# Latent attention: the softmax normalisation moved from ScalarE to GpSimd, and the software pipeline drawn out to ten steps

## The chip, the cores and the metric

The kernel runs on one core of a Trainium2 chip. The metric is the time of one execution on the device in microseconds (us); what is compared is the median of several executions. The engines are named as the profile names them: PE (TensorE matmuls), PEld (its weight loads), DVE (VectorE), ACT (ScalarE), POOL (GpSimd) and SP (SyncE, which here only issues DMAs). Each has its own queue of instructions and works through it in order; a semaphore wait at the head of a queue holds back everything behind it.

## The reference

Two transformer layers over 4 sequences of 256 tokens with 256 features (1024 tokens). Layer 0 is a multi-head latent attention and a mixture of experts (8 experts, 2 for each token, and a shared one); layer 1 is a 16-head attention and a ternary-weight feed-forward. Only the latent attention is touched:

```
q  = rmsnorm(x @ q_a_w.T) @ q_b_w.T          # 16 heads, 128 "nope" + 64 "rope" columns
kv = rmsnorm(ckv) @ kv_b_w.T                 # 16 heads, keys of 128, values of 128; ckv has 64 columns
q_pe, k_pe = rotary(q_pe), rotary(k_pe)
scores = einsum(query, key) * SCALE          # causal mask, per sequence 256 x 256
probs  = softmax(scores)
attn   = einsum(probs, v) ; out = attn @ o_w.T
```

## The kernel before

The kernel folds `kv_b_w` into the queries and into the output weights, so keys and values of all heads are the same 64 latent columns. Every operand of a matmul is split in a high and a low part (`three(...)` makes three matmuls of one product), which gives PE three times the matmuls, and ACT and DVE a copy (high) and a subtraction (low) for each operand.

The stage `latent_attention` handles 16 heads as 8 pairs, and in each pair 4 sequences by 2 heads, so 8 units per pair and U = 64 units `u`. One unit passes through: `scores` (PE, 6 matmuls), `mask` (DVE, two instructions, also the row minimum), `exp` (ACT, two instructions with row sums), `invert` (DVE, reciprocal of the sums), `norm` (before: ACT, two instructions, `ex` times `rs` into `pn`), `turn` (PE, 3 transposes), `probs_hi` (ACT), `probs_lo` (DVE), `context` (PE, 4 matmuls), `context_hi` (ACT), `context_lo` (DVE), `output` (PE, 6 matmuls), and for every second unit `add_out` (DVE).

Beside them run auxiliary pieces, 8 slots to a pair, which prepare the next pair: `fold_q` and `fold_v` (PE; weights folded, split by ACT and DVE) and four query projections (`PIECE`; 5 matmuls of 512 columns each). A projected piece `a` is multiplied by the rotary tables on DVE (`st`, `qt`; semaphore `scaled`), its halves are swapped by two DMAs that SP issues (`bt<-st`, line 568), added on POOL (`qt<-qt,bt`, line 876), rounded on ACT (`qh`, line 826) and subtracted on POOL (`ql`, line 879, semaphore `q_lo`). `scores` of the next pair wait for `q_lo`. POOL also splits the rotary weights (`rotary_lo`, line 860), splits half of an expert's weights in each of pairs 3 to 6 (line 887, "early"), and issues 16 indirect DMAs that scatter the tokens to their experts (line 894: 2 each at the end of pairs 1, 2, 3, 5, 6, and 3 each in pairs 4 and 7). SP, in its own order, also loads the weights of the next pair (`pk`, 832 KB) and the experts' weights (`raw`, 1 MB each).

The order of work of each engine is written out by hand: a loop over steps, in which an engine does the parts of unit `step - k`. Before, scores have k = 0, mask, exp and invert 1, norm, turn and both halves of the turned probabilities 2, context 3, its halves 3, output 4. POOL has no norm and runs through the pieces in a loop over the pairs, not over steps. The ten parts of the routing computation (`Routing.part`, lines 436 to 482, small DVE instructions between SBUF tiles) stand in DVE's queue at steps -3 to 6.

After this stage come the routed experts, the shared expert, and layer 1. Its attention (`second_attention`) is built alike, and there the normalisation is on POOL already (line 1860).

Of the kernel before, what the change touches and what calls it, by code (L numbers as in the profile page):

```python
# [484 lines left out]
SPARE = 2  # L485
# [3 lines left out]
def latent_attention(L):  # L489
# [4 lines left out]
    with ExitStack() as ctx:  # L494
        pk, pk_landed = L.pk, L.pk_landed

# [3 lines left out]
        qt = [L.within(f"qt{i}", [P, CH], F32, spare + 16 * P + CH * i) for i in range(2)]  # L500

        st = [L.within(f"st{i}", [P, CH], F32, spare + 16 * P + CH * (2 + i)) for i in range(2)]
        wvh = [L.sb(f"wvh{i}", [P, 2, D], F32R, ctx=ctx) for i in range(3)]
        wvl = [L.sb(f"wvl{i}", [P, 2, D], F32R, ctx=ctx) for i in range(3)]
        qh = [L.sb(f"qh{i}", [P, 2, T], F32R, ctx=ctx) for i in range(2)]
        ql = [L.sb(f"ql{i}", [P, 2, T], F32R, ctx=ctx) for i in range(2)]
        bt = [L.sb(f"bt{i}", [P, CH], ctx=ctx) for i in range(2)]
        sm = [L.sb(f"sm{i}", [P, 3 * P], ctx=ctx) for i in range(2)]
# [6 lines left out]
        nm = [L.sb(f"least{i}", [P, 2], ctx=ctx) for i in range(2)]  # L515
        sums = [L.sb(f"sums{i}", [P, 2], ctx=ctx) for i in range(2)]
        rs = [L.sb(f"rs{i}", [P, 2], ctx=ctx) for i in range(2)]
# [16 lines left out]
        NAUX = AUX * PAIRS  # L534
# [17 lines left out]
        with nc.Block() as block:  # L552

            @block.sync
            def _(sp):
# [28 lines left out]
            def _(pe):  # L584
                def aux(n):
                    p, i = n // AUX, n % AUX
                    if i > 1 and i not in PIECE:
                        return
                    out = x_ps[n % 2]
                    if i in (2, 3):  # L590
                        pe.wait_ge(w_lo, 2 * p + i - 1)
                    else:

                        wait(pe, scaled, 4 * p + {0: 0, 1: -1, 5: 2, 6: 1}[i])
                    w = pk
                    if i == 0:
                        pe.wait_ge(pk_landed, 16 * (p + 1))
                        for k in range(2):
                            for h in range(2):
                                c = K_NOPE + h * 2 * P + k * P  # L600
                                mm = nc.tensor.matmul(out[:, (2 * k + h) * CKV:(2 * k + h + 1) * CKV], w[:, c:c + P],
                                                      w[:, K_KB + h * CKV:K_KB + (h + 1) * CKV],
                                                      start=True, stop=True, skip_group_check=True)
                    elif i == 1:
                        for h in range(2):
                            mm = nc.tensor.matmul(out[:, h * D:(h + 1) * D], w[:, K_VB + h * P:K_VB + (h + 1) * P],
                                                  w[:, K_OW + h * D:K_OW + (h + 1) * D],
                                                  start=True, stop=True, skip_group_check=True)
                    else:
                        c, j = PIECE[i]  # L610
                        if i == 2:
                            pe.wait_ge(w_lo, 2 * p + 1)
                            pe.wait_ge(pe_lo, p + 1)
                        x, m = slice(c * CH, (c + 1) * CH), slice(j * P, (j + 1) * P)
                        wh, wl = wqh[p % 2], wql[p % 2]
                        three(nc, out[:], wh[:, 0, m], wl[:, 0, m], L.q0h[:, x], L.q0l[:, x], True, False)
                        nc.tensor.matmul(out[:], wh[:, 1, m], L.q1s[:, x], start=False, stop=False,
                                         skip_group_check=True)
                        mm = nc.tensor.matmul(out[:], wl[:, 1, m], L.q1s[:, x], start=False, stop=True,
                                              skip_group_check=True)  # L620
                    mm.then_inc(aux_done, 1)
# [34 lines left out]
                def output(u):  # L656
# [6 lines left out]
                    for r in range(2):  # L663
                        q = slice(r * P, (r + 1) * P)
                        mm = three(nc, o_ps[:, r, :], cxh[u % 2][:, q], cxl[u % 2][:, q],
                                   wvh[p % 3][:, h, :], wvl[p % 3][:, h, :], h == 0 and r == 0, h == 1 and r == 1)
# [1589 lines left out]
```

## Time and profile before

| | |
|---|---|
| median of 3 runs | 689.24 us (688.68 to 689.8) |
| the profiled execution, its own time | 685.99 us |
| its span in the profile | 684.2 us |
| mean granted PE clock | 0.948 of full |
| busy share of the span | PE 86%, DVE 72%, ACT 65%, POOL 53% |
| latent attention in it | 41.4 to about 284.5 us |

The page of the profile gives busy times of each engine over the whole span. Views by window, line and time give the rows further down: a line of the timeline has the start in us, the duration in us, engine and line, operation, the tiles written and read, and in brackets the idle time ahead of it with what ended it. A busy PE is not a PE at its peak, since the spans of its pipelined matmuls overlap; the distance between the starts of two matmuls is what one occupies.

### The profile page before, as it was taken

The numbers are of one execution on the slowest core, as the hardware profiler recorded it, in microseconds if no ns is written. First come the engines' busy times: TensorE is split into PE (matmuls) and PEld (weight loads), VectorE is DVE, ScalarE is ACT, GpSimd is POOL, SyncE is SP. The second block draws the span as 40 slices with busy tenths as digits, with TensorE's granted clock in tenths as the row PEclk, the third lists the DMA queues.
The fourth block names the chain that finished last, engine by engine and source line by source line (L and its number), as shares of the span: only waits on it lengthen the run. The fifth ranks groups of instructions, "written<-read, shape, count | busy, mean of one in ns | idle before, by whom it ended". The sixth has DMA issues, their size and how long they took to land. (4 is left out here: it accounts for less than half of the span.)

```text
span 684.2 us, 13182 instructions
## 1 busy us (share of the span) xinstructions
PE 585.6 (86%) x3766; PEld 521.1 (76%) x3766; DVE 495.4 (72%) x1549; ACT 445.7 (65%) x1240; POOL 361.8 (53%) x309
## 2 busy tenths in 40 slices
PE   3766799999999998599989897899948998889896
PEld 3655688888888897478778785688836897789886
DVE  5665877778778786586557454998854754899996
ACT  3624688887888888596445554543234863899995
POOL 0306244464555643055657666555356886675753
PEclk9668999999999999899999999999979999999999
DMA  9134222322242014145746772111008992034000
GB/s 298 70 135 131 67 93 82 119 103 90 101 136 82 25 40 155 49 156 166 272 155 190 272 263 74 40 32 31 24 1 273 115 123 60 1 47 64 17 17 17
DMA packets 45878, 71.56 MB, mean 105 GB/s; under 512 B 4336, under 2 KB 34928, under 8 KB 45296
## 3 DMA queue, kind: packets, MB, share of 16 engines
q1 hardware_dynamic: 44272, 66.53, 34.4%
q0 software_dynamic: 1536, 4.20, 1.9%
q8 instruction: 32, 0.52, 0.3%
q14 instruction: 38, 0.31, 0.2%
HBM read 51.04 MB, written 15.47 MB: 97 GB/s over the span
## 5 line engine op out<-in xcount | busy, mean ns | idle before, releaser
L1299 POOL TENSOR_TENSOR rw2l<-raw,rw2h 128x1024 fp32r<-128x1024 f32 x23 | 57.5, 2502 | 74.1 <-ACT rw2h L1216 74.1
L1860 POOL TENSOR_TENSOR pn<-ex,rs 128x384 f32<-128x384 f32 x64 | 52.8, 827 | 37.9 <-DVE rs L1795 37.9
L876 POOL TENSOR_TENSOR qt<-qt,bt 64x512 f32<-64x512 f32 x32 | 41.4, 1293 | 53.3 <-DMA bt<-st 51.9
L879 POOL TENSOR_TENSOR ql<-qt,qh 128x512 fp32r<-128x512 f32 x32 | 41.1, 1286 | 48.4 <-ACT qh L826 48.4
L184 PE MATMUL o_ps<-wvh,cxh 128*128 128x256 f32 x128 | 40.6, 317 | 21.0 <-DVE cxl L710 20.7
L184 PEld LDWEIGHTS o_ps<-wvh,cxh 128*128 128x128 f32 x128 | 24.1, 188 | 29.5 <-DVE cxl L710 29.5
L1216 ACT CAST rw2h<-raw 128x1024 fp32r<-128x1024 f32 x23 | 24.1, 1049 | 32.6 <-PE rd_ps L186 20.3
L715 DVE TENSOR_TENSOR ptl<-t_ps,pth 128x384 fp32r<-128x384 f32 x64 | 35.6, 557 | 11.6 <-ACT pth L791 9.9
L1683 PE MATMUL t_ps<-ident,pn 128*128 128x128 f32 x192 | 32.4, 278 | 8.9 <-DVE ptl L1800 8.0
L775 ACT ACTIVATE sm<-sm,least 128x128 f32<-128x128 f32 x64 | 25.7, 401 | 20.8 <-DVE least L691 20.4
L1745 ACT ACTIVATE ex<-sm,nm 128x256 f32<-128x256 f32 x64 | 33.0, 516 | 6.7 <-DVE nm L1790 6.2
L1800 DVE TENSOR_TENSOR ptl<-t_ps,pth 128x384 fp32r<-128x384 f32 x64 | 35.5, 555 | 1.4 <-ACT pth L1754 1.1
L186 PE MATMUL o_ps<-wvh,cxl 128*128 128x256 f32 x128 | 36.3, 284 | 0.0
L185 PE MATMUL o_ps<-wvl,cxh 128*128 128x256 f32 x128 | 36.1, 282 | 0.0
L1697 PE MATMUL c_ps<-pth,vz 128*128 128x256 f32 (+1 forms) x128 | 34.6, 292 | 0.0
L698 DVE RECIPROCAL rs<-sums 128x2 f32<-128x2 f32 x64 | 10.1, 158 | 33.4 <-ACT sm L777 33.4
L1408 ACT ACTIVATE sg<-g_ps 128x512 f32<-128x512 f32 x16 | 9.6, 598 | 37.5 <-PE g_ps L186 37.4
L791 ACT CAST pth<-t_ps 128x384 fp32r<-128x384 f32 x64 | 29.6, 462 | 6.6 <-PE t_ps L639 6.6
L639 PE MATMUL t_ps<-ident,pn 128*128 128x128 f32 x192 | 32.4, 279 | 1.0 <-ACT pn L785 0.9
L184 PE MATMUL rd_ps<-rw2h,ath 128*128 128x256 f32 x92 | 27.2, 295 | 6.9 <-DVE y L1270 5.9
L1754 ACT CAST pth<-t_ps 128x384 fp32r<-128x384 f32 x64 | 30.7, 480 | 3.4 <-PE t_ps L1683 1.2
L785 ACT ACTIVATE pn<-sm,rs 128x256 f32<-128x256 f32 x64 | 31.9, 498 | 0.0
(334 smaller groups left out, 2498.1 us busy)
## 6 DMA issues: line engine op xcount, KB each, us to landing
raw<-in_w SPq DMA_DIRECT2D x23, 512.0 KB, 3.8
raw<-in_w SPq DMA_DIRECT2D x8, 1024.0 KB, 5.2
pk<-in_pairs SPq DMA_DIRECT2D x8, 832.0 KB, 4.7
bt<-st SPq DMA_DIRECT2D x64, 64.0 KB, 2.0
qs<-heads SPq DMA_DIRECT2D x6, 512.0 KB, 17.5
kz<-heads SPq DMA_DIRECT2D x24, 128.0 KB, 12.6
expert_rows<-zero SPq DMA_DIRECT2D x1, 2944.0 KB, 15.4
xg<-expert_rows SPq DMA_DIRECT2D x23, 128.0 KB, 3.2
```

The costliest lines, as they stand in the source:

```text
L184: nc.tensor.matmul(out, wh, xh, start=start, stop=False, skip_group_check=True)
L185: nc.tensor.matmul(out, wh, xl, start=False, stop=False, skip_group_check=True)
L186: return nc.tensor.matmul(out, wl, xh, start=False, stop=stop, skip_group_check=True)
L639: mm = nc.tensor.transpose(t_ps[u % 2][:, i * P:(i + 1) * P], pn[u % 2][:, i * P:(i + 1) * P], L.ident[:])
L715: nc.vector.tensor_sub(ptl[u % 2][:], t_ps[u % 2][:, 0:3 * P], pth[u % 2][:]).then_inc(pt_lo, 1)
L876: nc.gpsimd.tensor_add(qt[a % 2][rows, :], qt[a % 2][rows, :], bt[b % 2][rows, :]).then_inc(q_added, 1)
L879: nc.gpsimd.tensor_sub(ql[p % 2][:, j, c * CH:(c + 1) * CH], qt[a % 2][:], qh[p % 2][:, j, c * CH:(c + 1) * CH]).then_inc(q_lo, 1)
L1299: nc.gpsimd.tensor_sub(w2l[i % 3][:], raw2[i % 3][:], w2h[i % 2][:]).then_inc(w2_lo, 1)
L1697: mm = nc.tensor.matmul(c_ps[g % 2][:, k * P:S], v, part[u % 3][:, k * S:S + k * P], start=(h % 4 == 0 and k == 0 and i == 0), stop=(h % 4 ...
L1745: nc.scalar.activation(ex[i][:, 0:S], sm[u % 2][:, 0:S], ACT.Exp, bias=nm[i][:, 0:1], accum_out=sums[i][:, 0:1])
L1800: nc.vector.tensor_sub(ptl[u % 3][:], t_ps[u % 2][:, 0:LIVE], pth[u % 3][:]).then_inc(pt_lo, 1)
L1860: nc.gpsimd.tensor_mul(pn[u % 3][:].rearrange("p (i c) -> p i c", c=P), ex[u % 4][:, 0:LIVE].rearrange("p (i c) -> p i c", c=P), rs[u % 4] ...
```

## The change

- `norm` goes from ACT (two instructions for a unit) to POOL (one instruction over 128x384, the reciprocals broadcast). The sum's reciprocal is kept three columns wide for it, so `invert` has two instructions.
- The offsets: scores 0, mask 1, exp 2, invert 3, norm 3, turn 4, both halves of the turned probabilities 5, context 6, its halves 7, output 8, add_out 9. There are four `sm`/`ex`, `least`, `sums`, `rs` and `qt` buffers in place of two. `context` waits for the low part of the context just before it.
- The pieces are laid out anew over the 8 slots (projections in slots 0, 2, 4, 6, `fold_v` in 1, `fold_q` of the next pair in 5), with their hand-overs a step or more apart: DVE scales in the step after the projection, POOL adds three steps after it, ACT and POOL split four steps after it.
- POOL now goes by steps: in each, first `norm`, then either the addition of a piece or its low part; `rotary_lo` in one step of eight; the early split at `step % 8 == 5`, the scatters at `step % 8 == 4`. The addition waits until the scatters issued so far have landed.
- The routing's parts stand at steps -11 to -2. There are 11 steps ahead of the first scores, and 10 behind the last.
- Three experts' weights (`SPARE = 3`) are loaded after the last piece, not two, since `bt` and two more `qt` lie in the space of one.

```diff
-SPARE = 2
+SPARE = 3
...
+        WV, NS = 3, 4
...
-        LEAD = 7
-        PIECE = {2: (0, 0), 3: (0, 1), 5: (1, 0), 6: (1, 1)}
+        LEAD = 8
+        HEAD = 3
+        PIECE = {0: (0, 0), 2: (0, 1), 4: (1, 0), 6: (1, 1)}
+        FOLD_V, FOLD_Q = 1, 5
+        BANK = {0: 0, 1: 1, 2: 0, 4: 1, 5: 0, 6: 1}
-        STEPS = range(-LEAD, U + 5)
+        STEPS = range(-LEAD - HEAD, U + 10)
...
 # sync
-                        wait(sp, q_added, a - 3)
+                        wait(sp, q_added, a - 1)
...
-                        if a % 4 == 1 and p + 1 < PAIRS:
+                        if a % 4 == 0 and p + 1 < PAIRS:
                             sp.wait_ge(w_lo, 2 * (p + 1))
                             sp.wait_ge(pe_lo, p + 1)
                             sp.dma_start(pk[:], L.dram["pairs"][p + 1]).then_inc(pk_landed, 16)
...
 # tensor
                 def context(u):
-                    wait(pe, cx_lo, u - 1)
+                    wait(pe, cx_lo, u)
...
                 for step in STEPS:
                     if 0 <= step < U:
                         scores(step)
-                    if 0 <= step - 4 < U:
-                        output(step - 4)
-                    if 0 <= step - 2 < U:
-                        turn(step - 2)
-                    if 0 <= step - 3 < U:
-                        context(step - 3)
-                    if 0 <= step + LEAD < NAUX:
-                        aux(step + LEAD)
+                    if 0 <= step - 4 < U:
+                        turn(step - 4)
+                    aux(step + LEAD)
+                    if 0 <= step - 8 < U:
+                        output(step - 8)
+                    if 0 <= step - 6 < U:
+                        context(step - 6)
...
 # vector
+                    nc.vector.reciprocal(rs[u % NS][:, 0:2], sums[u % NS][:])
+                    nc.vector.reciprocal(rs[u % NS][:, 2:3], sums[u % NS][:, 1:2]).then_inc(inverted, 1)
...
                 for step in STEPS:
+                    if 0 <= step - 9 < U and step % 2 == 0:
+                        add_out((step - 9) // 2)
+                    if 0 <= step - 3 < U:
+                        invert(step - 3)
                     if 0 <= step - 1 < U:
                         mask(step - 1)
+                    if 0 <= step - 7 < U:
+                        context_lo(step - 7)
+                    n = step + LEAD - 1
+                    if piece(n):
+                        scale(n)
...
+                    if 0 <= step - 5 < U:
+                        probs_lo(step - 5)
+                    if 0 <= step + LEAD + HEAD < Routing.PARTS:
+                        L.routing.part(dve, step + LEAD + HEAD)
...
 # scalar
-                def norm(u):
-                    act.wait_ge(inverted, u + 1)
-                    wait(act, turned, u - 1)
-                    i = u % 2
-                    nc.scalar.activation(pn[i][:, 0:P], ex[i][:, 0:P], ACT.Copy, scale=rs[i][:, 0:1])
-                    nc.scalar.activation(pn[i][:, P:3 * P], ex[i][:, P:3 * P], ACT.Copy,
-                                         scale=rs[i][:, 1:2]).then_inc(normed, 1)
...
                 for step in STEPS:
+                    n, p = step + LEAD, step // 8
+                    if 0 <= step - 7 < U:
+                        context_hi(step - 7)
+                    if 0 <= step - 5 < U:
+                        probs_hi(step - 5)
+                    if piece(n - 4):
+                        queries_hi(n - 4)
...
                     if 0 <= step - 2 < U:
+                        exp(step - 2)
+                    if step % 8 == 3 and 3 <= p < 3 + 2 * EARLY:
+                        expert_hi((p - 3) // 2, (p - 3) % 2)
...
 # gpsimd
+                def norm(u):
+                    pool.wait_ge(inverted, u + 1)
+                    wait(pool, turned, u - 1)
+                    nc.gpsimd.tensor_mul(pn[u % 2][:].rearrange("p (i c) -> p i c", c=P),
+                                         ex[u % NS][:].rearrange("p (i c) -> p i c", c=P),
+                                         rs[u % NS][:].unsqueeze(2).broadcast_to([P, 3, P])).then_inc(normed, 1)
+
+                def rotate(n):
+                    p, c, j, a = piece(n)
+                    b, rows = 2 * p + c, rope_rows(j)
+                    wait(pool, L.scattered, 16 * issued)
+                    pool.wait_ge(swapped[j], 16 * 2 * (b + 1))
+                    nc.gpsimd.tensor_add(qt[a % 4][rows, :], qt[a % 4][rows, :], bt[b % 2][rows, :]).then_inc(q_added, 1)
...
+                for step in STEPS:
+                    n, p = step + LEAD, step // 8
+                    if 0 <= step - 3 < U:
+                        norm(step - 3)
+                        pool.wait_ge(normed, step - 2)
+                    if piece(n - 3):
+                        rotate(n - 3)
+                    if piece(n - 4):
+                        queries_lo(n - 4)
+                    if folded_q(n - 2) is not None and n > 0:
+                        rotary_lo(folded_q(n - 2))
+                    if step % 8 == 5 and 3 <= p < 3 + 2 * EARLY:
+                        early((p - 3) // 2, (p - 3) % 2)
+                    if step % 8 == 4 and 0 <= p < PAIRS:
...
+                        for i in range(scatters(p), scatters(p + 1)):
+                            nc.gpsimd.indirect_dma_start(
```

## Rows read from the trace of the kernel before

**Rows 1.** Windows: length, busy of each engine, clock, DMA share, GB/s

```profile
157.13:184.97 27.84, 25.67 (x188) 23.52 (x186) 21.14 (x71) 22.96 (x73) 15.70 (x13) 1.00 0.30 99
...
590.00:650.00 60.00, 54.42 (x441) 51.11 (x441) 58.63 (x330) 56.53 (x211) 40.80 (x49) 1.00 0.24 37
```

**Rows 2.** Starts of mask: units 0, 8, 16, 24, 56, 63

```profile
59.53 0.29 DVE L688 CUSTOM_DVE_ANT_0 sm<-s_ps,consts 128x128 f32<-128x128 f32 x1
...
91.01 0.28 DVE L688 CUSTOM_DVE_ANT_0 sm<-s_ps,consts 128x128 f32<-128x128 f32 x1
...
117.89 0.28 DVE L688 CUSTOM_DVE_ANT_0 sm<-s_ps,consts 128x128 f32<-128x128 f32 x1
...
144.46 0.28 DVE L688 CUSTOM_DVE_ANT_0 sm<-s_ps,consts 128x128 f32<-128x128 f32 x1
...
254.18 0.28 DVE L688 CUSTOM_DVE_ANT_0 sm<-s_ps,consts 128x128 f32<-128x128 f32 x1
...
274.64 0.28 DVE L688 CUSTOM_DVE_ANT_0 sm<-s_ps,consts 128x128 f32<-128x128 f32 x1
```

**Rows 3.** Waits of 105 to 255 us: total, times, longest

```profile
PEld o_ps L184 <- DVE cxl L710: 15.2, 26, 1.0
```

**Rows 4.** Timeline of PE, a step with a projection, and the folds

```profile
110.36 0.28 PE L184 MATMUL s_ps<-koh,qh 128*128 128x256 f32 x1
...
112.59 0.39 PE L184 MATMUL x_ps<-q0h,wqh 128*128 128x512 f32 x1
...
113.74 0.28 PE L184 MATMUL s_ps<-keh,qh 128*128 128x256 f32 x1
...
92.75 1.00 PE L601 MATMUL x_ps<-pk 128*128 128x64 f32 x8
...
95.87 1.03 PE L606 MATMUL x_ps<-pk 128*128 128x256 f32 x4
96.54 0.47 PE L184 MATMUL s_ps<-koh,qh 128*128 128x256 f32 x1
```

**Rows 5.** DVE's reciprocal and ACT's norm in latent attention, by line

```profile
L698 DVE RECIPROCAL rs<-sums 128x2 f32<-128x2 f32 x44 | 7.0, 158 | 22.3 <-ACT sm L777 22.3
...
L784 ACT ACTIVATE pn<-sm,rs 128x128 f32<-128x128 f32 x44 | 17.8, 405 | 0.0
```

**Rows 6.** POOL's norm in layer 1, by line

```profile
L1860 POOL TENSOR_TENSOR pn<-ex,rs 128x384 f32<-128x384 f32 x64 | 52.8, 827 | 37.9 <-DVE rs L1795 37.9
```

**Rows 7.** Timeline of POOL, and of SP's swaps, around pair 3's end

```profile
175.16 0.75 POOL L860 TENSOR_TENSOR wql<-pk,wqh 128x256 fp32r<-128x256 f32 x1
...
178.01 1.28 POOL L879 TENSOR_TENSOR ql<-qt,qh 128x512 fp32r<-128x512 f32 x1 [0.73 <-ACT qh L826]
179.43 2.39 POOL L887 TENSOR_TENSOR w1l_all<-raw,w1h_all 128x1024 fp32r<-128x1024 f32 x1
...
183.39 0.96 POOL L894 DMA_INDIRECT expert_rows<-xn,rows  x1 [0.31 <-issue]
...
157.13 4.25 SPq L568 DMA_DIRECT2D bt<-st  x4
...
159.83 1.29 POOL L876 TENSOR_TENSOR qt<-qt,bt 64x512 f32<-64x512 f32 x1 [3.33 <-DMA bt<-st]
```

**Rows 8.** DVE and POOL at 77 us: a routing instruction beside POOL's

```profile
77.79 1.31 POOL L879 TENSOR_TENSOR ql<-qt,qh 128x512 fp32r<-128x512 f32 x1 [1.30 <-ACT qh L826]
...
77.73 0.23 DVE L473 TENSOR_TENSOR rt<-rt,before 128x64 f32<-128x64 f32 x1
77.87 1.30 DVE L474 TENSOR_TENSOR rt<-rt,before 128x64 f32<-128x64 f32 x1
```

**Rows 9.** The stage's end, and DMA issues with median us to landing

```profile
283.81 0.69 DVE L705 TENSOR_TENSOR XR<-o_ps,XR 128x512 f32<-128x512 f32 x1 [1.07 <-PE o_ps L186]
...
pk<-in_pairs SPq DMA_DIRECT2D x8, 832.0 KB, 4.7
```

**Rows 10.** Layer 1's reciprocal, ns min/median/max

```profile
L1795 DVE RECIPROCAL rs<-sums x64: 133/142/145, 578.6 to 674.1; 128x1 f32<-128x1 f32 x64
```

More of the change, by code:

```diff
@@ L514, in latent_attention @@
         cxl = [L.sb(f"cxl{i}", [P, S], F32R, ctx=ctx) for i in range(2)]
[L515 to L517 removed]
+        nm = [L.sb(f"least{i}", [P, 2], ctx=ctx) for i in range(NS)]
+        sums = [L.sb(f"sums{i}", [P, 2], ctx=ctx) for i in range(NS)]
+        rs = [L.sb(f"rs{i}", [P, 3], ctx=ctx) for i in range(NS)]
         s_ps = [L.ps(f"s_ps{i}", [P, 2, S], ctx=ctx) for i in range(2)]
@@ L584, in _, with fold_q @@
             def _(pe):
+                def fold_q(q, out):
+                    pe.wait_ge(pk_landed, 16 * (q + 1))
+                    wait(pe, scaled, 4 * (q - 1) + 2)
+                    for k in range(2):
+                        for h in range(2):
+                            c = K_NOPE + h * 2 * P + k * P
+                            mm = nc.tensor.matmul(out[:, (2 * k + h) * CKV:(2 * k + h + 1) * CKV], pk[:, c:c + P],
+                                                  pk[:, K_KB + h * CKV:K_KB + (h + 1) * CKV],
+                                                  start=True, stop=True, skip_group_check=True)
+                    mm.then_inc(aux_done, 1)
@@ new lines, in fold_v, with project @@
+                def fold_v(p, out):
+                    wait(pe, scaled, 4 * p)
+                    for h in range(2):
+                        mm = nc.tensor.matmul(out[:, h * D:(h + 1) * D], pk[:, K_VB + h * P:K_VB + (h + 1) * P],
+                                              pk[:, K_OW + h * D:K_OW + (h + 1) * D],
+                                              start=True, stop=True, skip_group_check=True)
+                    mm.then_inc(aux_done, 1)
+                def project(p, c, j, a, out):
+                    if a % 4 == 0:
+                        pe.wait_ge(pe_lo, p + 1)
+                        pe.wait_ge(w_lo, 2 * p + 1)
+                    elif a % 4 == 2:
+                        pe.wait_ge(w_lo, 2 * p + 2)
+                    else:
+                        pe.wait_ge(scaled, a)
+                    x, m = slice(c * CH, (c + 1) * CH), slice(j * P, (j + 1) * P)
+                    wh, wl = wqh[p % 2], wql[p % 2]
+                    three(nc, out[:], wh[:, 0, m], wl[:, 0, m], L.q0h[:, x], L.q0l[:, x], True, False)
+                    nc.tensor.matmul(out[:], wh[:, 1, m], L.q1s[:, x], start=False, stop=False,
+                                     skip_group_check=True)
+                    nc.tensor.matmul(out[:], wl[:, 1, m], L.q1s[:, x], start=False, stop=True,
+                                     skip_group_check=True).then_inc(aux_done, 1)
@@ L585, in aux @@
                 def aux(n):
-                    p, i = n // AUX, n % AUX
-                    if i > 1 and i not in PIECE:
+                    if n % AUX not in BANK:
                         return
[L589 to L620, printed above, removed]
@@ L621, in aux @@
-                    mm.then_inc(aux_done, 1)
+                    out = x_ps[BANK[n % AUX]]
+                    if folded_q(n) is not None:
+                        fold_q(folded_q(n), out)
+                    if folded_v(n) is not None:
+                        fold_v(folded_v(n), out)
+                    if piece(n):
+                        project(*piece(n), out)
                 def scores(u):
@@ L750, in _ @@
                     if 0 <= step - 1 < U:
                         mask(step - 1)
-                    if 0 <= step + LEAD - 1 < NAUX:
-                        aux_fold_lo(step + LEAD - 1)
-                        aux_scale(step + LEAD - 1)
-                    if 0 <= step - 4 < U and step % 2:
-                        add_out((step - 4) // 2)
-                    if 0 <= step - 1 < U:
-                        invert(step - 1)
-                    if 0 <= step - 2 < U:
-                        probs_lo(step - 2)
@@ L761, in _ @@
-                    if 0 <= step - 3 < U:
-                        context_lo(step - 3)
-                    if step + LEAD >= 4 and step + LEAD - 4 < Routing.PARTS:
-                        L.routing.part(dve, step + LEAD - 4)
+                    if 0 <= step - 7 < U:
+                        context_lo(step - 7)
+                    n = step + LEAD - 1
+                    if piece(n):
+                        scale(n)
+                    if folded_q(n) is not None:
+                        fold_q_lo(folded_q(n))
@@ new lines, in _ @@
+                issued = 0
+                rotary_lo(0)
+                for step in STEPS:
[12 more added lines that the diff above has]
+                    if step % 8 == 4 and 0 <= p < PAIRS:
+                        if p == 1:
+                            pool.wait_ge(L.xs_clear, 16)
+                            pool.wait_ge(L.routing.routed, 1)
+                        for i in range(scatters(p), scatters(p + 1)):
+                            nc.gpsimd.indirect_dma_start(
+                                L.xs, bass.IndirectOffsetOnAxis(ap=L.rows[:, i // NT, i % NT:i % NT + 1], axis=0),
+                                L.xn[:, i % NT, :], None).then_inc(L.scattered, 16)
+                        issued = scatters(p + 1)
```

188 lines of the change are left out of this document (83 added, 105 removed).

## The prediction

> **What bounds the kernel now.** First the windows. In a pair of latent attention in mid-stage (27.84 us) PE is busy 25.67 us by its overlapping spans, ACT 22.96, DVE 21.14, POOL 15.70 [rows 1]: nobody is full, yet PE has to be looked at by starts. A step with a projection takes 113.74 - 110.36 = 3.38 us of PE with no gap, and its projection 113.74 - 112.59 = 1.15 of that, so scores, output, turn and context occupy 2.23 us; `fold_v` occupies 96.54 - 95.87 = 0.67 us, and `fold_q`, whose row of 1.00 us runs into what follows by about as much (0.3), about 0.7 us [rows 4]. A pair costs PE 8 x 2.23 + 4 x 1.15 + 1.4 = 23.8 us. The starts of mask give what a pair really takes: 26.88 us for pair 1, 26.57 for pair 2, (254.18 - 144.46) / 4 = 27.4 for pairs 3 to 6, 31.48 for pair 0, and 20.46 for the last seven steps, 2.92 a step although no projections are left there [rows 2]. So a loop between the engines bounds it, not a full queue. The waits say which: PE's weight loads for `output` wait for `cxl` from DVE (15.2 us in 150) [rows 3], and DVE, ahead of its reciprocal, waits 22.3 us for ACT's exp [rows 5]. mask, exp, invert and norm of one unit lie within about one step, and DVE stands still in mid-queue until ACT has done exp.
>
> **What the change takes from ACT and gives to DVE and POOL.** ACT loses norm, an instruction of 0.405 us [rows 5] and one twice as wide, which is no shorter and at most twice as long: 0.8 to 1.2 us a unit. At 0.8 it is 6.5 us a pair, so ACT comes to 16.5 us a pair, off the path whichever it is. DVE gains one reciprocal of one column a unit; its nearest rows are 0.158 us for two columns [rows 5] and 0.142 for one [rows 10], so 8 x 0.15 = 1.2, and DVE comes to 22.3 us, under PE's 23.8, and with exp two steps back it needn't stand still. POOL gains norm: 0.827 us for the same shape in layer 1 [rows 6], 6.6 us a pair, 7.3 with 0.08 us for each wait on its own semaphore. To be bounded: that layer's norm competes with a DVE busy 58.63 of 60 us [rows 1], so it is not cheaper here than 0.82 and hardly dearer than 0.9.
>
> **A quiet pair after.** With every hand-over a step long, the loops are slack. The shortest is context, `cxh`, `cxl`, next context: 0.5 + 0.4 + 0.4 us and three hand-overs of 0.1, 1.6 us against a step of 3. ACT's exp, DVE's invert, POOL's norm and addition, ACT's `qh` and exp again come to about 4.5 us, but over two steps. So PE's 23.8 us should bound. How near such a pipeline comes to its bound: layer 1's keeps DVE busy 97.7% [rows 1], so 23.8 / 0.977 = 24.3 us. Bounds: 23.8, and 26.7 (today's pairs 1 and 2). I take 24.3, since the waits that are there now are those which the new offsets lengthen.
>
> **Pairs in which POOL is late.** POOL now has norm in the queue that PE's turn waits for, and what is queued ahead of a norm delays it. An ordinary pair of steps costs it two norms, an addition 1.29 and a low part 1.28 [rows 7]: 4.6 us against 5.9. Norm ends some 1.9 us into PE's step (`add_out` 0.69, invert 0.3, norm 0.83, hand-overs), and turn needs it 0.7 us into the next: 1.8 us of slack. At step 4 of eight come two scatters, 0.96 us each and 0.31 between [rows 7], 2.5 us; the addition behind waits until they have landed. A swap takes 2.70 us from issue to POOL's start (157.13 to 159.83 [rows 7]); less the scatter's 0.96 and the norm between, 0.3 to 0.8 us of that wait are left, I take 0.6. At step 5 follows in pairs 3 to 6 the early split, 2.39 us [rows 7]. Counted from step 4: norm and low part end at 3.2, scatters at 5.7, norm 6.6, addition (from 7.2) 8.5, split 11.0, next norm 11.9. Turn wants that one at 3 x 2.97 + 0.72 = 9.6. PE stands 2.3 us, and once a pair; POOL's whole load is 4 x 2.57 + 7.3 + 0.75 + 2.5 + 0.6 + 2.5 = 23.9 us and about 0.8 for its other self-waits, so it catches up by the next pair. Against the base of 24.3, which already has 0.5 us of give, a pair takes 26.3. In pair 4, with three scatters, 1.27 us more, 27.5. Without the split (pairs 1 and 2) the norm is there at 9.4 and the cost is about 0.3: 24.6.
>
> **Start and end.** Routing leaves DVE's queue between masks. Those ten parts hold pair 0 up now: it takes about 4 us more than others [rows 2]. In the new order they stand in the 11 steps ahead of the first scores, which are bound by latency (weights, fold, projection, swap) and then by DVE's some 13 us of work there. `fold_q` of pair 1 now stands ahead of the first scores and waits for `pk`, 4.7 us from its issue [rows 9], and the addition order puts `pe_lo` late; I count the first mask as 0.5 us later than now. Then pair 0 is filling: PE owes no outputs, two contexts and four turns, some 14 us, DVE and POOL some 16 each, with latency 19.5, against 31.48 now: gain 12.0. What it leaves is owed at the end. From the last mask to the end of the last `add_out` it is now 283.81 + 0.69 - 274.64 = 9.9 us [rows 2, 9]. After, eight steps follow it, with DVE 1.3 to 1.6 and PE 1.5 us each and the context loop of 1.6 us, 2.0 a step: 16.5 us, a loss of 6.6.
>
> The last seven steps have no projections: 2.23 us of PE, 2.2 of DVE; at 2.43 each 17.0 us against 20.46, gain 3.5.
>
> **The sum.** -12.0 + 0.5 (start) - (53.45 - 49.2) = -4.3 (pairs 1, 2) - (109.7 - 106.4) = -3.3 (pairs 3 to 6: 3 x 26.3 + 27.5) - 3.5 (last steps) + 6.6 (drain) = -16.0 us. The third late `raw` load is issued at step 58, some 30 us before the stage ends, and 3 MB need less, so nothing is given back behind it. The profiled execution's own time of 685.99 gives 670.0 us; the median of the runs is 3.25 us above that execution, so 689.24 - 16.0 = 673 us.
>
> **A rule weighed.** One routing instruction, a product of two SBUF tiles, took 1.30 us where its like took 0.23; POOL's subtraction ran from 77.79 to 79.10, and DVE's ended at 79.17 [rows 8]. POOL's norm makes such meetings commoner. Layer 1's reciprocals stay between 133 and 145 ns beside a POOL busy 68% [rows 1, 10], so I charge nothing for them. The Trainium skill (SBUF — State Buffer, "Who interferes with whom") says that a DVE instruction with two SBUF inputs and a GpSimd one that reads SBUF exclude each other, and with one input outside the two-port modes not; the trace agrees. By that rule the moved routing parts profit and nothing in the steady state suffers, as every product there has one input in PSUM.
>
> **Rivals.**
> (a) POOL's lateness is absorbed: scatters and split fall where PE has slack. Pairs 3 to 6 take 24.6 like 1 and 2, 8 us less: 665 us. For it: the average load of POOL fits. Against: the 1.8 us of slack were counted against 4.1. Chance 0.18.
> (b) The middle doesn't gain: a loop that I count as slack bounds, and pairs 1 to 6 stay as they are. Then start, last steps and drain are left: -12.0 + 0.5 - 3.5 + 6.6 = -8.4, 681 us. For it: PE's busy spans already fill 92% of a pair. Chance 0.22.
> (c) Slower, by the swaps: additions now stand between norms, so a late DMA holds up turn. A swap must have landed 5.0 us after `scaled` and needs 2.7, slack 2.3. Behind `pk` (4.7 us) or a `raw` of 1 MB, a swap issued right after lands up to 2.4 us too late. There are 12 such loads. It decides for slower once all are hit and each meeting costs 1.4 us or more; at the full 2.4, 29 us: 702; halfway, 12 x 2.0 = 24, 697. Against: the loads are issued some 3 us before the next swap, so most of the excess is gone. Chance 0.12.
> (d) Nothing measurable, two of these partly cancelling: 0.03.
>
> My own case has 0.45: 668 to 679, as the late pairs may cost 1 us less or 1.5 more each. The range that holds 8 in 10 reaches to (a) and (b): 663 to 685. Within 0.2% (1.4 us) a measurement can't tell a change. Faster 0.85, same 0.03, slower 0.12.
>
> **What would show it.** Right: pairs 1 and 2 at 24 to 25 us between masks, PE without gaps; in pairs 3 to 6 one gap of PE of 2 us ahead of turn, released by POOL's norm, at step 7 of eight; ACT under 70% busy; first masks 2 us apart; 16 us from last mask to the last `add_out`. Wrong: gaps in every pair of steps (b), or POOL idle ahead of line 876's successor for DMA (c).

## The result, and the profile after

The changed kernel takes 683.42 us (median of 10 runs, 679.81 to 685.73) against 689.55 (10 runs, 686.78 to 694.72): ratio 0.9899, 95% interval 0.9875 to 0.9922. It is faster by 6 us (1.0%), where 16 were forecast, and the time is inside the range. The profiled execution lies at the slow end of its runs (span 683.9 us, against 684.2 before), so stages are compared here, not spans.

The starts of mask for units 0, 8, 16, 24, 32, 56 and 63, and the last addition, in the timeline of DVE after; they answer to [rows 2, 9].

```profile
62.91 0.27 DVE L718 CUSTOM_DVE_ANT_0 sm<-s_ps,consts 128x128 f32<-128x128 f32 x1
...
82.59 0.27 DVE L718 CUSTOM_DVE_ANT_0 sm<-s_ps,consts 128x128 f32<-128x128 f32 x1
...
109.06 0.26 DVE L718 CUSTOM_DVE_ANT_0 sm<-s_ps,consts 128x128 f32<-128x128 f32 x1
...
134.69 0.26 DVE L718 CUSTOM_DVE_ANT_0 sm<-s_ps,consts 128x128 f32<-128x128 f32 x1
...
161.95 0.27 DVE L718 CUSTOM_DVE_ANT_0 sm<-s_ps,consts 128x128 f32<-128x128 f32 x1
...
246.91 0.27 DVE L718 CUSTOM_DVE_ANT_0 sm<-s_ps,consts 128x128 f32<-128x128 f32 x1
...
264.10 0.27 DVE L718 CUSTOM_DVE_ANT_0 sm<-s_ps,consts 128x128 f32<-128x128 f32 x1
...
276.63 0.69 DVE L736 TENSOR_TENSOR XR<-o_ps,XR 128x512 f32<-128x512 f32 x1 [1.07 <-PE o_ps L186]
```

The stage ends at 277.3 us, 7.2 earlier than before. By parts, the first as a time from the span's start, the others as differences:

| part | before | forecast | after |
|---|---|---|---|
| first mask | 59.5 | +0.5 | 62.9 (+3.4) |
| pair 0 | 31.5 | -12.0 | 19.7 (-11.8) |
| pairs 1 and 2 | 53.45 | -4.3 | 52.1 (-1.35) |
| pairs 3 to 6 | 109.7 | -3.3 | 112.2 (+2.5) |
| last seven steps | 20.5 | -3.5 | 17.2 (-3.3) |
| last mask to the end of the last addition | 9.9 | +6.6 | 13.2 (+3.4) |
| sum | | -16.0 | -7.2 |

So pair 0 and the last steps came out as counted. The pairs in mid-stage did not: they lost 8.7 us of what was forecast. Their windows (pairs 2, 3 and 4; columns as in [rows 1]):

```profile
109.06:134.69 25.63, 24.97 (x186) 23.24 (x185) 20.82 (x81) 16.21 (x55) 19.68 (x20) 1.00 0.33 106
134.69:161.95 27.26, 24.02 (x183) 22.67 (x182) 20.98 (x80) 17.21 (x56) 21.62 (x20) 1.00 0.37 115
161.95:191.15 29.20, 24.87 (x186) 23.20 (x185) 20.99 (x81) 17.14 (x56) 22.95 (x22) 1.00 0.26 83
```

ACT is down to 17.2 us a pair, where 16.5 were counted. POOL isn't full either, but the pairs grow with what POOL has to do. Who waits for it is shown by the waits of pair 3 (134.69 to 161.95 us):

```profile
ACT qh L845 <- POOL qt L897: 2.6, 2, 1.5
DVE rs L728 <- ACT sm L806: 2.1, 3, 1.6
DVE wql L766 <- ACT wqh L832: 2.0, 1, 2.0
PEld x_ps L184 <- POOL wql L880: 1.8, 1, 1.8
PEld t_ps L670 <- POOL pn L887: 1.8, 1, 1.8
PE t_ps L670 <- POOL pn L887: 1.6, 1, 1.6
PE x_ps L184 <- POOL wql L880: 1.6, 1, 1.6
```

PE's turn waits 1.6 us for POOL's norm; that wait was forecast, at 2.3 us. But PE's next projection waits another 1.6 us for the rotary weights (`wql`), which POOL subtracts in step 7, behind the same backlog. The two together are the 3.2 us that this pair takes above PE's own work of 24.08 us (found further down). And a third way doesn't show on PE's lines at all: ACT waits 1.5 us for POOL's addition. It matters where the other two are absent. Here it is in pair 2, which has scatters and no split (timeline, all engines, lines picked):

```profile
123.83 0.96 POOL L935 DMA_INDIRECT expert_rows<-xn,rows  x1 [0.30 <-issue]
...
124.82 0.83 POOL L887 TENSOR_TENSOR pn<-sm,rs 128x384 f32<-128x384 f32 x1
...
126.36 1.29 POOL L897 TENSOR_TENSOR qt<-qt,bt 64x512 f32<-64x512 f32 x1 [0.71 <-DVE rs L729]
...
127.69 0.62 ACT L845 CAST qh<-qt 128x512 fp32r<-128x512 f32 x1 [1.55 <-POOL qt L897]
...
128.21 0.37 ACT L832 CAST wqh<-x_ps 128x256 fp32r<-128x256 f32 x1
...
128.61 0.42 DVE L766 TENSOR_TENSOR wql<-x_ps,wqh 128x256 fp32r<-128x256 f32 x1 [1.99 <-ACT wqh L832]
...
129.65 0.52 PE L670 MATMUL t_ps<-ident,pn 128*128 128x128 f32 x3 [0.23 <-DVE ptl L746]
```

Read downwards: the last scatter ends at 124.79, POOL's norm at 125.65, and POOL stands 0.71 us until the scatters have landed (the bracket names the event that the profile saw last, a reciprocal that was long done; in the run with the norm on ACT, which has no norm between, the same wait is named for what it is, further down). The addition ends at 127.65, ACT rounds at 127.69 after 1.55 us of idling, then the fold that stood behind it; DVE has idled 1.99 us for that fold, with `ptl` behind it, and PE's turn waits for `ptl`. PE shows gaps of a few tenths, spread over two steps, yet the pair takes 25.6 us and not 24.1.

### The profile page after: what moved, and what is told of

The parts are those of the page before. It is cut to its first block and busy times, and to the rows that moved or that the text cites. A ratio compares the mean times of both kernels' runs of the same rounds, so it can differ in the third digit from the quotient of the medians.

```text
span 683.9 us, 13187 instructions
## 1 busy us (share of the span) xinstructions
PE 584.8 (86%) x3766; PEld 521.3 (76%) x3766; DVE 494.0 (72%) x1613; ACT 399.6 (58%) x1112; POOL 415.3 (61%) x373
## 5 line engine op out<-in xcount | busy, mean ns | idle before, releaser
L887 POOL TENSOR_TENSOR pn<-sm,rs 128x384 f32<-128x384 f32 x64 | 53.0, 828 | 31.2 <-DVE rs L729 16.1
L817 ACT CAST cxh<-c_ps 128x256 fp32r<-128x256 f32 x64 | 23.8, 372 | 59.3 <-PE c_ps L681 59.2
L1258 ACT CAST rw2h<-raw 128x1024 fp32r<-128x1024 f32 x23 | 24.1, 1047 | 35.0 <-PE rd_ps L186 29.4
L741 DVE TENSOR_TENSOR cxl<-c_ps,cxh 128x256 fp32r<-128x256 f32 x64 | 26.8, 419 | 17.7 <-ACT cxh L817 16.8
L845 ACT CAST qh<-qt 128x512 fp32r<-128x512 f32 x32 | 20.1, 627 | 32.8 <-POOL qt L897 32.8
L184 PE MATMUL rd_ps<-rw2h,ath 128*128 128x256 f32 x92 | 26.6, 290 | 10.1 <-DVE y L1312 9.3
L1739 PE MATMUL c_ps<-pth,vz 128*128 128x256 f32 (+1 forms) x128 | 34.6, 292 | 0.0
L1796 ACT CAST pth<-t_ps 128x384 fp32r<-128x384 f32 x64 | 30.8, 481 | 3.3 <-PE t_ps L1725 1.2
L670 PEld LDWEIGHTS t_ps<-ident,pn 128*128 128x128 f32 x192 | 22.0, 141 | 13.7 <-POOL pn L887 10.6
```

Of the source, the lines that this page charges most:

```text
L184: nc.tensor.matmul(out, wh, xh, start=start, stop=False, skip_group_check=True)
L670: mm = nc.tensor.transpose(t_ps[u % 2][:, i * P:(i + 1) * P], pn[u % 2][:, i * P:(i + 1) * P], L.ident[:])
L887: nc.gpsimd.tensor_mul(pn[u % 2][:].rearrange("p (i c) -> p i c", c=P), ex[u % NS][:].rearrange("p (i c) -> p i c", c=P), rs[u % NS][:].un ...
L1739: mm = nc.tensor.matmul(c_ps[g % 2][:, k * P:S], v, part[u % 3][:, k * S:S + k * P], start=(h % 4 == 0 and k == 0 and i == 0), stop=(h % 4 ...
L1796: nc.scalar.copy(pth[u % 3][:], t_ps[u % 2][:, 0:LIVE]).then_inc(pt_hi, 1)
```

## Experiments

All are timed against the kernel before on the same chip in five rounds, unless said otherwise. "Stage end" is the end of the last addition in the run's profile, "pairs" are differences of mask starts, from pair 1 to pair 6 where six are given.

**The changed kernel again**

> The changed kernel once more, to see which of its differences repeat. Theory A (the loss is inside the stage, the rest is chance of one execution): in latent attention the same numbers to 0.3 us (first mask 62.9, pairs 26.5, 25.6, 27.3, 29.2, 27.9, 27.9, last add_out ends at 277.3, 7.2 us earlier than before), while what lies behind the stage, 406.6 us in the first profile against 399.7 before, comes out differently, 400 to 406. Theory B (the change gives time back in the later stages for a reason of its own): 406 to 407 again. The ratio to the kernel before is 0.990 for both.

683.78 us, ratio 0.9933 (0.9911 to 0.9954). Pairs 26.43, 25.59, 27.24, 29.21, 27.92, 27.89: the same within 0.05 us. The first mask came 2.3 us earlier (60.6), so did the last, and the stage ended at 274.5. Behind it lay 403.0 us, not 406.6.

**The kernel before again, and with the late weight load** (profiled once each)

```diff
-SPARE = 2
+SPARE = 3
```

> The kernel before once more, for its profile. In latent attention the pairs should repeat to 0.1 us (31.5, 26.9, 26.6, 27.8, 27.6, 27.5, 26.9). What lies behind the stage took 399.7 us in the one profile of before and 403.0 to 406.6 in five of the changed kernel and its variants. Theory A (chance of one execution): 403 to 405 here too. Theory B (the change itself costs some 4 us later on): 399 to 401.

> The kernel before with one edit, SPARE = 3, so that three experts' weights, not two, are loaded after the last query piece. If that late load costs time in the routed experts (theory B's likeliest way), the span from their first to their last transposition of tokens is 117 to 119 us as in the changed kernel's variants, against 114.8 before, and what lies behind the stage takes some 4 us more than in the other run of before. If not, both are as there, within 1.5 us.

Behind the stage lay 403.4 us in the first and 402.6 in the second, against 399.7 in the profile of before; first to last transposition of the routed experts took 117.1 and 114.8 us. With the ten-step order it was 399.9 to 406.6 in the 11 profiles whose scatters stand early enough, mean 403.2, against a mean of 401.9 in three. So the 6.9 us that the first two profiles show as lost behind the stage are mostly chance; the later load isn't their cause. A remainder of 1 to 2 us stays open. The first mask is later on average, 62.3 against 60.1 us over all profiles.

**The split moved away from the scatters**

```diff
-                    if step % 8 == 3 and 3 <= p < 3 + 2 * EARLY:     # ACT
+                    if step % 8 == 0 and 3 <= p < 3 + 2 * EARLY:
-                    if step % 8 == 5 and 3 <= p < 3 + 2 * EARLY:     # POOL
+                    if step % 8 == 1 and 3 <= p < 3 + 2 * EARLY:
```

> The expert's weight split goes from step 5 of eight, behind the scatters, to step 1 (ACT's half from step 3 to step 0). Nothing else. Theory 1 (POOL is late once a pair, because scatters and split stand together, and hands it on by two waits, turn for the norm and the next pair's projection for the rotary weights, 1.6 us each): both waits of PE shrink under 0.5 us in pairs 3, 5 and 6, those pairs take 25.5 to 26.3 us, pair 4 about 27, and the stage ends 6 to 8 us earlier than in the changed kernel, at 269 to 271. Theory 2 (POOL's average load bounds these pairs): pairs 3 to 6 stay at 27 to 29 us and the stage's end within 1.5 us.

672.71 us, ratio 0.9764 (0.9737 to 0.9792): 11 us off the changed kernel, of which pairs 1 to 6 account for 9.2. Pairs 3 to 6 take 25.6, 26.9, 25.6, 25.0; pair 3 is now like pair 2 (25.6), and pair 1 stays at 26.5. The window of pair 3:

```profile
133.42:159.00 25.58, 24.96 (x186) 23.24 (x185) 20.81 (x81) 17.14 (x57) 22.02 (x21) 1.00 0.34 107
```

POOL is busy 22.0 us in it, no less than the 21.6 of the changed kernel's pair 3, though the pair is 1.7 us shorter: not its average load, but the burst was the cause. Neither turn nor projection waits for POOL in that pair any more.

**The rotary weights ahead of the norm in step 7**

```diff
+                    if folded_q(n - 2) is not None and n > 0:
+                        rotary_lo(folded_q(n - 2))
                     if 0 <= step - 3 < U:
                         norm(step - 3)
...
-                    if folded_q(n - 2) is not None and n > 0:
-                        rotary_lo(folded_q(n - 2))
```

> In step 7 of eight POOL subtracts the rotary weights ahead of the norm and the addition, not behind them. Nothing else. Theory 1: the projection's wait for the rotary weights (1.6 us in pairs 3, 4, 5) is a second way in which POOL's lateness reaches PE. It vanishes (2.2 us earlier), the norm of that step is 0.8 us later but has slack; 1 to 1.6 us less in each of pairs 3, 4, 5, so 3 to 5 us in all. Rival: the wait moves to turn for the norm and nothing is won, within 1 us.

> Both edits that won by themselves: the split moved to step 1, the rotary weights ahead of the norm in step 7. The second gave 0.85 us in pair 1 and 0.3 in pair 2, where no split is, and 1.1 and 1.9 in pairs 4 to 6, part of it lateness from the split that is gone now. I expect 0.3 to 0.9 a pair, 2 to 4 us in the stage, the kernel at 669 to 671 us. Rival: nothing, since with the split moved no projection waits for the rotary weights any more.

Alone: 680.68 us, ratio 0.9881 (0.9858 to 0.9903), pairs 25.6, 25.3, 27.8, 28.1, 26.8, 26.0: 1.1 to 1.9 us less in pairs 4 to 6 and 0.85 in pair 1, but 0.5 more in pair 3. With the split moved: 673.18 us, ratio 0.9769 (0.9726 to 0.9811), against 672.71 without it, so the kernel gains nothing. The pairs do: 25.7, 25.3, 25.3, 26.6, 25.3, 24.7, together 2.1 us less, 0.8 of it in pair 1. Pair 0 gives 0.65 back (20.35 against 19.70, and 20.39 with this edit alone), and the first mask lay 1.1 us later in this profile, so the stage ends at 266.7 against 267.0. The wait was real, and it was one of the ways of the same lateness.

**ACT's rounding of the queries behind exp; one scatter at a time** (both with the split moved)

```diff
-                    if piece(n - 4):                     # ahead of the folds
-                        queries_hi(n - 4)
...
                     if 0 <= step - 2 < U:
                         exp(step - 2)
+                    if piece(n - 4):
+                        queries_hi(n - 4)
...
-                    if step % 8 == 4 and 0 <= p < PAIRS:
+                    if step % 8 in (2, 4, 6) and 0 <= p < PAIRS:   # one scatter each
```

> The version with the split moved, and ACT's rounding of the queries moved from ahead of the folds and exp to behind exp, so that it no longer holds them when POOL's addition is late behind the scatters. Theory 3 (pairs 1 and 2 take 26.5 and 25.6 us, not 24.1, since ACT waits for the late addition with fold and exp behind it, and DVE waits for ACT): those pairs fall to 24.3 to 25.2, the others likewise by about 1, the stage's end 5 to 8 us earlier than with the split moved alone, the kernel 1% faster than that. Rival: POOL's low part, which now gets its operand later, delays the next norm and the gain is lost: within 1.5 us, or slower.

> The version with the split moved, and the two or three scatters of a pair issued one each at steps 2, 4 and 6 of eight, not together at step 4. Theory 1: the lateness of POOL behind the scatters is what still costs 1.5 us in each of pairs 1 to 3, 5, 6 and 2.8 in pair 4; with one scatter at a time POOL stays within its slack, pairs take 24.2 to 25 us, 6 to 10 us less in the stage. Rival: each scatter's landing is now waited for on its own (0.6 us more each), and the pairs gain under 0.5.

Both missed. Behind exp: 676.52 us, pairs 26.5, 26.1, 25.9, 27.2, 27.6, 25.8, stage end 269.6. ACT's wait went down, and its place was taken by two others (waits of 80 to 134 us):

```profile
DVE cxl L741 <- ACT cxh L817: 10.3, 8, 2.9
PEld x_ps L184 <- POOL wql L880: 5.1, 3, 1.8
PE x_ps L184 <- POOL wql L880: 4.4, 3, 1.6
```

The low part, which gets its operand later, holds up POOL's rotary weights behind it. One at a time: 677.06 us, pairs 27.2, 26.7, 26.4, 27.5, 27.2, 24.9. Each scatter is now waited for on its own, and the one at step 2 far longer than the 0.7 us of the burst (timeline of POOL and of SP):

```profile
116.54 0.33 SPq L596 DMA_DIRECT2D pk<-in_pairs  x1
...
117.01 1.01 POOL L936 DMA_INDIRECT expert_rows<-xn,rows  x1 [0.28 <-POOL ql L904]
118.05 0.84 POOL L887 TENSOR_TENSOR pn<-sm,rs 128x384 f32<-128x384 f32 x1
121.72 1.29 POOL L897 TENSOR_TENSOR qt<-qt,bt 64x512 f32<-64x512 f32 x1 [2.84 <-issue]
```

POOL stands 2.84 us behind a norm. The load of `pk` had been issued 0.5 us ahead of this scatter, which landed 4.6 us after its issue; the next one, at 125.56 us and with no load ahead, took 2.4 us. That the load is the cause was not tried by itself.

**The landing waited for two steps later** (with the split moved)

```diff
                         rotate(n - 3)
+                        issued = landing
...
-                        issued = scatters(p + 1)
+                        landing = scatters(p + 1)
```

> The version with the split moved; the addition that follows the scatters no longer waits until they have landed, the one two steps later does. Nothing else. If the 0.7 us that POOL stands there is handed on to ACT's rounding of the queries, as the addition has next to no slack, pairs 1 to 6 lose 0.5 to 0.7 us each, 3 to 4 us in the stage. Rival (the addition has slack, the stall comes from the norms): within 0.2 us a pair.

669.95 us, ratio 0.9704 (0.9664 to 0.9744); pairs 25.8, 25.0, 25.0, 26.3, 25.0, 24.4, each 0.6 to 0.7 less, stage end 264.5. The 0.7 us had been handed on nearly in full: the addition has next to no slack.

**The scatters out of the pairs** (first with the split moved, then with it at step 5)

```diff
-                    if step % 8 == 4 and 0 <= p < PAIRS:
+                    if step >= 58:
...
+                        first = step - 58 if step < 67 else 9 + 2 * (step - 67)
+                        for i in range(first, min(first + (1 if step < 67 else 2), 2 * NT)):
```

> The version with the split moved; the 16 scatters are issued from step 58 on (one a step up to 66, then two), where the pieces are done, so pairs 1 to 6 have none. It tells what the scatters cost in a pair. If POOL's lateness behind them is the whole of what pairs 1 and 2 take over PE's 24.1 us, these pairs fall from 26.5 and 25.6 to 24.1 to 24.5 and pairs 3 to 6, with the split, to 24.3 to 25. The last scatter lands late, so up to 4 us may be lost ahead of the routed experts. Rival (the loops of the pipeline cost it): pairs 1 and 2 stay above 25.3.

> The scatters from step 58 on, the split left at step 5, the norm on POOL. If split and scatters are late only together, the pairs 3 to 6 take 24.1 to 24.6 us. If the split at step 5 is late by itself (2.39 us against a slack of 1.8, and the rotary weights behind it in step 7), they take 25 to 26 and pairs 1 and 2 24.1 to 24.9.

666.15 us, ratio 0.9657 (0.9618 to 0.9696); pairs 24.9, 24.08, 24.08, 24.08, 24.08, 23.4, stage end 256.9. Pair 3's window:

```profile
130.50:154.58 24.08, 24.08 (x186) 23.12 (x186) 20.91 (x81) 17.14 (x57) 20.06 (x19) 1.00 0.33 103
```

PE is busy without a gap, so 24.08 us is its own work of a pair, 0.3 above the 23.8 counted [rows 4]; pair 6 has no `fold_q` and takes 0.7 less. Pair 1 keeps 0.8 us, and why is open. With the split at step 5: 668.63 us, ratio 0.9678 (0.9639 to 0.9718), pairs 24.9, 24.1, 24.1, 24.8, 24.8, 24.7, between the two cases that were expected: the split by itself costs 0 to 1.3 us a pair.

The scatters now stand too late for what follows the stage. The first transposition of the routed experts starts 5.8 us behind the stage's end, and 5.7 with the split at step 5, where it is 1.6 us in the changed kernel:

```profile
258.18 0.96 POOL L936 DMA_INDIRECT expert_rows<-xn,rows  x1 [0.31 <-issue]
...
262.69 0.69 PE L1201 MATMUL tx_ps<-ident,xg 128*128 128x128 f32 x2 [6.49 <-DMA xg<-expert_rows]
```

So about 4 us of what the pairs won are lost here, as the expectation feared.

**The norm on ACT in the ten-step order** (split at step 5; split at step 1; split at step 1 and scatters last)

```diff
                     if 0 <= step - 2 < U:
                         exp(step - 2)
+                    if 0 <= step - 3 < U:
+                        norm(step - 3)        # ACT, two instructions; gone from POOL
```

> The changed kernel with the normalisation back on ACT (two instructions a unit, at the end of ACT's step), so the ten-step pipeline alone. Theory 1 (POOL's queue costs the stalls): no wait of turn for POOL; ACT comes to 23.5 us of a pair, the pairs take 24.5 to 26 us, the stage ends 6 to 12 us earlier than in the changed kernel. Rival (the pipeline's own loops cost it): pairs 3 to 6 stay at 27 us or more. A third: ACT now bounds, all pairs alike at 26 to 27.

> The split moved and the normalisation on ACT: it tells what POOL's norm is worth once the split is out of its way. With the norm on POOL this order took 672.7 us. Theory 1: on ACT, with POOL's queue short by 6.6 us a pair, moving the split brings little (1 to 3 us on the 680.1 of the same with the split at step 5), so 677 to 679, and the norm on POOL is worth 5 us. Rival: POOL's norm is worth nothing in itself, this comes to 671 to 673 too.

> The scatters from step 58 on, the split at step 1, and the norm on ACT. With the norm on POOL this took 24.08 us a pair and 666.2 us in all. Theory 4 (the ten-step order is the whole gain, and the norm's engine doesn't matter as long as neither queue is late): 24.1 to 24.4 a pair, within 1.5 us in all. Rival (ACT at 23.5 us of a pair is too full and hands its own lateness on): 24.7 us or more a pair, 4 us or more slower.

| | norm on POOL | norm on ACT |
|---|---|---|
| as changed | 683.8, stage end 274.5 | 680.14 (0.9832 to 0.9888), 271.5 |
| split moved | 672.7, 267.0 | 668.94 (0.9667 to 0.9771), 263.5 |
| split moved, scatters last | 666.2, 256.9 | 662.55 (0.9558 to 0.9633), 257.3 |

As changed, the pairs on ACT take 25.2, 24.9, 25.8, 28.3, 27.2 and 25.9 us, so pairs 4 and 5 are nearly as slow as with the norm on POOL (29.2 and 27.9). POOL's lateness needs no norm in its queue to reach PE. In pair 4 it goes by the addition, which waits for the scatters, and by ACT, where the norm now stands behind the rounding of the queries; turn then waits 3.2 us for ACT (timeline, and last a line of the waits of 159.56 to 187.82 us):

```profile
179.25 1.27 POOL L900 TENSOR_TENSOR qt<-qt,bt 64x512 f32<-64x512 f32 x1 [2.22 <-DMA expert_rows<-xn,rows]
...
180.56 0.62 ACT L853 CAST qh<-qt 128x512 fp32r<-128x512 f32 x1 [3.69 <-POOL qt L900]
...
PE t_ps L670 <- ACT pn L814: 3.2, 1, 3.2
```

With the split moved the pairs take 24.3 to 26.2 us; the 668.94 us are below both cases that were expected (677 to 679, and 671 to 673). With the scatters last as well, pairs 1 to 5 take 24.1:

```profile
131.13:155.23 24.10, 24.10 (x187) 23.14 (x186) 20.93 (x80) 22.32 (x73) 13.44 (x11) 1.00 0.34 102
```

That is the same pair with ACT at 22.3 us and POOL at 13.4. So in the stage POOL's norm is worth nothing when neither queue is late. When POOL is, it costs: pairs 1 to 6 together are 7.0 us shorter with the norm on ACT in the first row, and 4.7 in the second. In the last row the medians differ by 3.6 us while the stages' ends differ by 0.4 the other way. There the norm costs behind the stage, by the same queue. With no norm to wait for, POOL issues the last scatter 6.7 us earlier, and the first transposition starts 1.4 us behind the stage's end, not 5.8:

```profile
251.52 0.96 POOL L936 DMA_INDIRECT expert_rows<-xn,rows  x1 [0.30 <-issue]
...
258.75 0.41 PE L1201 MATMUL tx_ps<-ident,xg 128*128 128x128 f32 x2 [2.16 <-PEq L114]
```

The best version is this one, 27 us faster than before and 21 faster than the changed kernel.

**The norm on POOL without the longer pipeline**

```diff
-                for p in range(PAIRS):
...
+                for step in STEPS:                 # POOL, the offsets of the kernel before
+                    n = step + LEAD - 3
+                    if 0 <= step - 2 < U:
+                        norm(step - 2)
```

> The kernel before with its own offsets and orders, only the norm put on POOL (which goes by steps for it, norm first, then addition and low part of a piece in one step), and the third reciprocal column. Theory 4: without a step between invert and turn the norm stands in the loop of one step behind up to 3 to 5 us of POOL's other work, so every piece, split and scatter stops PE: pairs of 30 to 36 us, the kernel 3 to 8% slower than before. Rival (ACT's load was the bound before): pairs under 27 us, faster than before.

747.01 us, ratio 1.0834 (1.0784 to 1.0884), slightly worse than expected; pairs 1 to 3 take 34.6, 34.3 and 35.8 us. POOL had to go by steps for it, with the addition and the low part of a piece in one step, so this run changes POOL's order along with the norm's engine. In pair 2 the waits stand in a ring, each engine for the one ahead of it:

```profile
POOL pn L858 <- DVE rs L699: 8.9, 2, 4.7
ACT qh L819 <- POOL qt L880: 7.4, 4, 2.5
DVE rs L698 <- ACT sm L778: 6.8, 4, 2.8
PEld o_ps L184 <- DVE cxl L711: 5.5, 6, 1.8
```

POOL waits for the reciprocal, DVE for exp, and ACT stands ahead of exp for POOL's addition.

## Why the prediction was wrong

- Right: what bounds the kernel before. Loops between engines did: with the norm on ACT, and ACT as full as before (22.3 us of a pair against 22.96), a pair takes 24.1 us in the new order where it took 27.8. PE's own work of a pair was 24.08 us where 23.8 was counted and 24.3 taken.
- Right: ACT's relief within 0.7 us of a pair, the duration of POOL's norm (827 ns), DVE staying off the path (21.0 us of a pair, where 22.3 were counted), pair 0 (19.7 against 19.5), the last seven steps (17.2 against 17.0).
- Wrong, and the main miss: the step **pairs in which POOL is late**. It counted the backlog well (scatters, 0.7 us of landing, addition, split), but followed it to one consumer only, turn, with 1.8 us of slack. The rotary weights for the next projection sit in the same queue, another 1.6 us in pairs 3 to 5; and the addition itself, ahead of ACT's rounding with folds and exp behind, had no slack. The prediction had that path among its loops, as norm, addition, rounding and exp of 4.5 us over two steps, and called it slack; the scatters and their landing were not added to it. With them it is 4.5 + 2.5 + 0.6 = 7.6 us against two steps of 2.97, so 1.7 us too long, an estimate from the prediction's own figures; pair 2 took 1.5 us above 24.08. So pairs 1 and 2 lost 2.2 and 1.3 us over the base of 24.3 where 0.3 was taken, and pairs 3 to 6 took 27.3, 29.2, 27.9, 27.9 where 26.3 was taken, and 27.5 for pair 4. With the split moved and the scatters last pairs 2 to 5 take 24.08, with the norm still on POOL, which shows the cause; the experiments on a single wait show that taking one away lets the next take its place.
- Mis-sized: the start, 3.4 us in this pair of profiles where 0.5 was taken, and 2.3 on average over all; in the first profile PE waited 3.1 us for `pk` and 1.6 for the rotary weights there, two waits that were seen and priced too low. The drain, 3.4 where 6.6 was: its eight steps take 13.2 us together, 1.65 each, not 2.0.
- Rival (a), lateness absorbed, is refuted. Rival (b), nothing gained in the middle, has the outcome (pairs 1 to 6 +1.1 us in sum) but not the cause: no loop bounds, since the pairs fall to PE's work when POOL isn't late. Rival (c), swaps behind loads, had no part in pairs 1 to 6: of 105 to 255 us the waits show no more than 0.5 us of POOL for a swap.
- The rule weighed: the one product did profit, the moved routing parts as a whole hardly did: their 35 instructions take 10.1 us of DVE here and 9.4 in the second profile, 9.7 before. The product that took 1.30 us beside POOL's subtraction [rows 8] takes 0.22 now, as POOL's next instruction starts only 0.11 us ahead of its end. Others with two SBUF tiles moved into POOL's instructions instead. The comparison of line 479 takes 1.36 us beside POOL's addition, where it took 0.33 before; the longest of the seven additions of line 467 takes 1.25, where none took over 0.16; lines 451 and 469 take 0.4 us more each. Reductions and reciprocals, which have one SBUF input, keep their times: the reduction of line 475 takes 0.22 us amid POOL's subtraction, and the reciprocals beside a busier POOL stay at 0.13 to 0.17. (The scalar operation of line 482, with one as well, took 0.77 us beside POOL's addition in the second profile, where it took 0.17 before.) The trace agrees with the rule for instructions with two SBUF inputs (the Trainium skill, SBUF — State Buffer, "Who interferes with whom"); the step from it to a gain was wrong.

```profile
58.12 0.22 DVE L474 TENSOR_TENSOR rt<-rt,before 128x64 f32<-128x64 f32 x1
58.23 1.28 POOL L904 TENSOR_TENSOR ql<-qt,qh 128x512 fp32r<-128x512 f32 x1 [0.79 <-ACT qh L845]
58.37 0.22 DVE L475 TENSOR_REDUCE rv<-rt 128x8 f32<-128x64 f32 x1
...
59.69 1.26 POOL L897 TENSOR_TENSOR qt<-qt,bt 64x512 f32<-64x512 f32 x1 [0.18 <-DMA bt<-st]
59.79 1.36 DVE L479 TENSOR_TENSOR tcmp<-route_consts,en 1x184 f32<-1x184 f32 x1
```

## What to carry to other kernels

When an instruction moves into another engine's in-order queue, its average load says little; what counts is the longest burst ahead of each instruction against the slack of every consumer of that engine, also those that had waited there all along. Find the queue's rare bulky items first (scatters, weight splits) and put them where no one waits; here that was worth 17 us, while in each of the three orders the kernel was 3.6 to 3.8 us faster with the normalisation on ACT (in the second the intervals overlap a little). Look behind the stage too: scatters that are in nobody's way there can be late for the next stage. The ten-step order with the norm left on ACT took 680.1 us against 689.0; it brings the longer pipeline, the new places of the pieces and the routing ahead of the scores at once, and which of them pays was not separated. A version that removes one of several equal waits tells little, as the next one takes its place.

## What the runs showed of the hardware

- A scatter of 128 rows issued by POOL kept POOL for about 1.0 us and landed 2.4 us after its issue (the median of the two in pair 2 of the changed kernel). It took 4.6 us where an 832 KB load had been issued 0.5 us ahead of it, and a median of 6.2 us in pair 7 of the changed kernel, where three 1 MB loads had been issued just ahead. That the loads are the reason was not tried by itself.
- DVE instructions with two SBUF inputs got longer beside a POOL instruction (1.30 and 1.36 us, where the same two took 0.22 and 0.33 at another time); reductions and reciprocals with one did not.
- The same kernel's stages differ by up to 4 us between executions (399.7 and 403.4 us behind the stage in two profiles of the kernel before, 406.6 and 403.0 in two of the changed one), so a single profile of this kernel can't carry an argument about a few microseconds.
